# A decoder layer in fp32 on one core: small products as fp32r passes of high and low parts, normalization on ScalarE, another order of turns

**Profiler page.** How to read it: one execution, slowest core, us unless ns; L and a number is a source line. 1 busy time by engine, 2 the same in 40 slices (tenths; PEclk the granted TensorE clock), 3 DMA queues, 4 the chain that set the end, 5 groups by cost and what they waited for, 6 DMA issues and landing times.

```text
span 997.4 us, 22252 instructions
## 1 busy us (share of the span) xinstructions
PE 950.3 (95%) x7840; PEld 934.4 (94%) x7840; DVE 874.8 (88%) x2388; ACT 404.3 (41%) x1102; POOL 520.3 (52%) x702
## 2 busy tenths in 40 slices
PE   5588999999999999999999999999999999999897
PEld 3577999999999999999999999999999999999886
DVE  2488899999999999999999999999999999999883
ACT  2434344334344443434444343444444344443231
POOL 4056555455456555545654554565455456545540
PEclk9899999999999999999999999999999999999999
DMA  6410100111110011111001111100111110000000
GB/s 157 150 54 27 28 13 26 38 38 38 37 36 10 26 36 36 36 36 36 12 24 36 36 36 36 36 15 22 36 36 36 36 36 18 19 11 11 11 23 22
DMA packets 42050, 35.24 MB, mean 35 GB/s; under 512 B 12936, under 2 KB 41760, under 8 KB 42016
## 3 DMA queue, kind: packets, MB, share of 16 engines
q1 hardware_dynamic: 42016, 34.79, 11.3%
HBM read 26.39 MB, written 8.39 MB: 35 GB/s over the span
## 4 chain that ended last, share of the span: by engine, by line
PE 87%; DVE 7%; SPq 2%; DMA 1%; issue 1%; POOL 1%; ACT 0%; POOLq 0%; DVEq 0%; ACTq 0%
PE pH L724 17%; PE pH L742 17%; PE pV L495 9%; PE pA L495 8%; PE pB L495 7%; PE pC L495 5%; PE pD L495 4%; PE pH L727 3%; PE pE L495 2%; PE pB L614 2%; PE pB L618 2%; PE pB L578 1%; PE pD L578 1%; PE pC L578 1%; PE pE L578 1%; SPq L292 1%
## 5 line engine op out<-in xcount | busy, mean ns | idle before, releaser
L424 POOL TENSOR_TENSOR ve<-mv,eps_xattn 128x2 f32<-128x2 f32 x96 | 19.2, 200 | 287.1 <-DVE mv L979 287.1
L426 POOL TENSOR_TENSOR rstd<-ve,half 128x2 f32<-128x2 f32 x192 | 144.7, 754 | 15.0
L975 DVE BATCH_NORM_STATS2 st<-work 128x6 f32<-128x256 f32 x384 | 144.6, 418 | 6.6
L724 PE MATMUL pH<-x2T_hi,w_hi 128*128 128x256 f32 x512 | 149.0, 291 | 0.9 <-DVE work L1155 0.9
L742 PE MATMUL pH<-w_hi,hid_hi 128*128 128x256 f32 x512 | 147.0, 287 | 0.0
L742 PE MATMUL pH<-w_lo,hid_hi 128*128 128x256 f32 x512 | 144.4, 282 | 0.0
L742 PE MATMUL pH<-w_hi,hid_lo 128*128 128x256 f32 x512 | 144.3, 282 | 0.0
L724 PE MATMUL pH<-x2T_lo,w_hi 128*128 128x256 f32 x512 | 143.1, 280 | 0.0
L724 PE MATMUL pH<-x2T_hi,w_lo 128*128 128x256 f32 x512 | 142.9, 279 | 0.0
L986 DVE TENSOR_SCALAR work<-work,mv,rstd 128x256 f32<-128x256 f32 x256 | 122.3, 519 | 3.3 <-POOL rstd L426 2.3
L897 ACT ACTIVATE hid_hi<-pH 128x512 fp32r<-128x512 f32 x128 | 76.3, 596 | 109.8 <-PE pH L727 109.8
(11 more groups left out here) (212 smaller groups left out, 2970.1 us busy)
## 6 DMA issues: line engine op xcount, KB each, us to landing
x_sb<-in_x SPq DMA_DIRECT2D x32, 256.0 KB, 2.7
xT_sb<-in_xT SPq DMA_DIRECT2D x32, 256.0 KB, 2.9
out<-work SPq DMA_DIRECT2D x32, 256.0 KB, 2.2
ctx_sb<-in_ctxT SPq DMA_DIRECT2D x32, 120.0 KB, 3.0
work<-in_w1T SPq DMA_DIRECT2D x1, 1024.0 KB, 11.9
work<-in_w2T SPq DMA_DIRECT2D x1, 1024.0 KB, 14.4
work<-in_basisT SPq DMA_DIRECT2D x1, 256.0 KB, 3.9
work<-in_WqT SPq DMA_DIRECT2D x1, 256.0 KB, 5.0
```

The costliest lines, as they stand in the source:

```text
L426: pool.tensor_tensor(rstd[k][:, :], ve[k][:, :], half[:, :], ALU.pow).then_inc(s_rstd[k], 1)
L724: pe.matmul(pH[f % 2][:, cols(n, S)], lhs, rhs, start=(m == 0), stop=False)
L975: t = dve.bn_stats(st[k][:, c, :], src[:, c, :])
```

**Timings so far.**

| | before |
|---|---|
| median of 3 runs | 998.04 us (996.43 to 998.17) |
| profiled execution: time, span of the core | 999.11 us, 997.4 us |
| busy over the span: TensorE, its weight load | 950.3 us (95%), 934.4 us (94%) |
| VectorE, ScalarE, GpSimd | 874.8 us (88%), 404.3 us (41%), 520.3 us (52%) |
| chain of waits that ended last | TensorE 87%, VectorE 7% |
| mean granted TensorE clock | 0.994 |

**Task.**

```python
x = LN(x + retention(x))      # q, k, v, o weights = basis @ coeffs.T, 64 channels
                               # scores * decay**(distance-1), no softmax
x = LN(x + xattn(x, ctx))     # a = softmax(causal(x Wq Wk^T x^T / 16)) (x Wv) + x ; h = LNg(a)
                               # c = softmax(h Wcq Wck^T ctx^T / 16) (ctx Wcv) + h   ; h = LNg(c)
                               # relu(LNg(relu(h W1 + b1) + h)), LNg with gamma and beta
x = LN(x + ffn(x))            # p = softmax(x rw^T + rb); top 4 of 16 blocks of 64 hidden units kept
                               # relu(x w1^T + b1) masked by block, then @ w2^T + b2
```

**Modification.**

1. The six fp32 products run as three fp32r passes each (for the values and the logits the high and low weights lie side by side in one pass, and a second pass adds the low part of the data). This needs high and low parts of x, of the keys, of q and k, of G for all tokens and of h, which ScalarE, VectorE and GpSimd write. The plain copies G, x1T and x2T go.
2. The six normalizations move from VectorE's `tensor_scalar` to ScalarE's `activation(Identity, scale, bias)`; GpSimd forms the bias with two more small operations.
3. In the routing, a copy and a mask computation on VectorE go; the mask comes out of the transposed marks by a Relu, with the large factor in `expand`.
4. The lists of turns are new on every engine; the first and last turns therefore have lags of up to 8 in place of 5.
5. Preparation: the biases are loaded once instead of twice and broadcast when read, sequence 1 is loaded earlier, and the low parts of the feed-forward weights are written by GpSimd.

```diff
     "tensor": [
-        ("qkv", 0), ("zt", 2), ("g", 1), ("mt", 4), ("cs", 2), ("sc", 0), ("h0", 4), ("cpt", 2),
-        ("s", 1), ("cpv", 2), ("ret", 0), ("v", 1), ("h1", 4), ("pt", 1), ("h2", 4), ("out1", 0),
-        ("x2t", 3), ("z3t", 2), ("pv", 1), ("h3", 4), ("ctx", 0), ("w1", 2), ("y0", 4), ("lg", 3),
-        ("x1t", 0), ("y1", 4),
+        ("ctx", 2), ("w1", 4), ("lg", 5), ("y1", 6), ("x1t", 2), ("zt", 3), ("y0", 6), ("qkv", 1), ("g", 2),
+        ("cs", 3), ("mt", 5), ("h0", 5), ("sc", 1), ("cpt", 3), ("s", 2), ("h1", 5), ("cpv", 3), ("v", 2),
+        ("ret", 1), ("pt", 2), ("x2t", 4), ("h2", 5), ("out1", 1), ("pv", 2), ("z3t", 3), ("h3", 5),
     ],
     "scalar": [
-        ("x1t", 1), ("ctx", 1), ("lg", 4), ("zt", 2), ("qkv", 0), ("mt", 4), ("g", 1), ("cs", 2),
-        ("cx", 0), ("cpt", 2), ("h0", 4), ("ret", 0), ("s", 1), ("v", 1), ("h1", 4), ("pt", 1),
-        ("h2", 4), ("z3t", 2), ("x2t", 3), ("h3", 4),
+        ("ln1", 2), ("ctx", 2), ("cx", 1), ("ln2", 3), ("x1t", 2), ("zt", 3), ("lg", 5), ("ln4", 4), ("qkv", 1),
+        ("g", 2), ("mt", 5), ("cs", 3), ("cpt", 3), ("h0", 5), ("s", 2), ("ln5", 4), ("v", 2), ("ret", 1),
+        ("h1", 5), ("pt", 2), ("x2t", 4), ("ln3", 3), ("h2", 5), ("z3t", 3), ("ln6", 6), ("h3", 5), ("xs", 0),
     ],
     "vector": [
-        ("sc", 0), ("h0", 4), ("s", 1), ("cpv", 2), ("ret", 0), ("ln5", 3), ("v", 1), ("ln3", 2),
-        ("pt", 1), ("h1", 4), ("out1", 0), ("h2", 4), ("z3t", 2), ("ln6", 5), ("pv", 1), ("h3", 4),
-        ("x2t", 3), ("ln1", 0), ("w1", 2), ("x1t", 0), ("ln2", 1), ("lg", 3), ("ln4", 2), ("tk", 3),
-        ("ctx", 0), ("y1", 4), ("cs", 1), ("g", 0), ("x2sum", 2), ("cpt", 1),
+        ("h0", 5), ("cpv", 3), ("v", 2), ("ret", 1), ("h1", 5), ("pt", 2), ("x2t", 4), ("out1", 1), ("h2", 5),
+        ("z3t", 3), ("pv", 2), ("h3", 5), ("w1", 3), ("lg", 4), ("x1t", 1), ("ctx", 1), ("zt", 2), ("tk", 4),
+        ("y1", 5), ("qkv", 0), ("cs", 2), ("g", 1), ("x2sum", 3), ("cpt", 2), ("sc", 0), ("s", 1),
     ],
     "gpsimd": [
-        ("x2sum", 3), ("cpv", 2), ("cx", 0), ("ln3", 2), ("out1", 0), ("ln5", 3), ("pv", 1),
-        ("w1", 2), ("ln4", 2), ("ln2", 1), ("y1", 4),
+        ("x2sum", 6), ("y1", 8), ("cx", 3), ("cpv", 5), ("ln5", 6), ("ln3", 5), ("out1", 3), ("pv", 4),
+        ("xs", 2), ("w1", 5), ("ln4", 5), ("ln2", 4),
     ],
...
                 after(pool, s_mv[k], b + 1)
-                pool.tensor_tensor(ve[k][:, :], mv[k][:, :, 1], eps[:, :], ALU.add).then_inc(s_ve[k], 1)
-                after(pool, s_ve[k], b + 1)
-                pool.tensor_tensor(rstd[k][:, :], ve[k][:, :], half[:, :], ALU.pow).then_inc(s_rstd[k], 1)
+                pool.tensor_tensor(ve[k][:, :], mv[k][:, :, 1], eps[:, :], ALU.add).then_inc(s_norm[k], 1)
+                after(pool, s_norm[k], b * NORM + 1)
+                pool.tensor_tensor(rstd[k][:, :], ve[k][:, :], half[:, :], ALU.pow).then_inc(s_norm[k], 1)
+                after(pool, s_norm[k], b * NORM + 2)
+                pool.tensor_tensor(scaled[k][:, :], mv[k][:, :, 0], rstd[k][:, :], ALU.mult).then_inc(s_norm[k], 1)
+                after(pool, s_norm[k], b * NORM + 3)
+                pool.tensor_tensor(shift[k][:, :], scaled[k][:, :], minus[:, :], ALU.mult).then_inc(s_norm[k], 1)
...
             def qkv(b, par):
-                ready(pe, b, ("rounded", ROUNDED["qkv_w"]))
-                pe.wait_ge(s_xT[par], loads(b, par))
+                ready(pe, b, ("rest", REST["qkv_lo"]))
+                after(pe, s["xl"], b + 1)
                 after(pe, s["x1p"], b)
-                product(pA[:, 0:S], [(qkv_w[:, k, 0:2 * CH], xT_sb[par][:, k, :]) for k in range(KC)])
-                for c in range(TC):
-                    mm = product(pA[:, S + CH * c:S + CH * c + CH],
-                                 [(xT_sb[par][:, k, cols(c)], qkv_w[:, k, 2 * CH:3 * CH]) for k in range(KC)])
+                terms = []
+                for k in range(KC):
+                    terms += split(qkv_w[:, k, 0:QV], qkv_w[:, k, QL:QL + QV], x_hi[:, k, :], x_lo[:, k, :])
+                product(pA[:, 0:S], terms)
+
+                for c in range(TC):
+                    at = S + QV * c
+                    for k in range(KC):
+                        pe.matmul(pA[:, at:at + QV], x_hi[:, k, cols(c)], qkv_w[:, k, QV:QL], start=(k == 0),
+                                  stop=False)
+                        mm = pe.matmul(pA[:, at:at + CH], x_lo[:, k, cols(c)], qkv_w[:, k, QV:QV + CH], start=False,
+                                       stop=(k == KC - 1))
                 mm.then_inc(s["qkv_mm"], 1)
 
...
             def sc(b, par):
-                after(pe, s["v"], b + 1)
-                product(pA[:, 0:256], [(kT[:, P:S], qT[:, :])])
-                product(pA[:, 256:384], [(kT[:, 0:P], qT[:, 0:P])]).then_inc(s["sc_mm"], 1)
+                after(pe, s["qk"], b + 1)
+
+                product(pA[:, 0:256], [(k_hi[:, P:S], q_both[:, :]), (k_lo[:, P:S], q_both[:, :])])
+                product(pA[:, 256:384], [(k_hi[:, 0:P], q_both[:, 0:P]), (k_lo[:, 0:P], q_both[:, 0:P])])\
+                    .then_inc(s["sc_mm"], 1)
...
                 for c in range(KC):
-                    product(pV[:, SC * c:SC * c + SC],
-                            [(McT[:, k, cols(c)], ctx_sb[par][:, k, :]) for k in range(KC)])
+                    terms = []
+                    for k in range(KC):
+                        terms += split(Mc_hi[:, k, cols(c)], Mc_lo[:, k, cols(c)], ctx_hi[:, k, :], ctx_lo[:, k, :])
+                    product(pV[:, SC * c:SC * c + SC], terms)
...
-                terms = []
-                for k in range(KC):
-                    terms += split(G_hi[:, k, :], G_lo[:, k, :], x1T_hi[:, k, :], x1T_lo[:, k, :])
-                for n, (lhs, rhs) in enumerate(terms):
+                def scores(tokens, keys):
+                    terms = []
+                    for k in range(KC):
+                        terms += split(G_hi[:, k, tokens], G_lo[:, k, tokens], x1T_hi[:, k, keys], x1T_lo[:, k, keys])
+                    return terms
+
+                for n, (lhs, rhs) in enumerate(scores(slice(P, S), slice(0, S))):
...
-                for k in range(KC):
-                    mm = pe.matmul(pB[:, 256:384], G[:, k, :], x1T[:, k, :], start=False, stop=(k == KC - 1))
+                first = scores(slice(0, P), slice(0, P))
+                for n, (lhs, rhs) in enumerate(first):
+                    mm = pe.matmul(pB[:, 256:384], lhs, rhs, start=False, stop=(n == len(first) - 1))
                 mm.then_inc(s["s_mm"], 1)
...
             def cs(b, par):
-                after(pe, s["hT"], b + 1)
-                after(pe, s["Vc"], b + 1)
-                for c in range(TC):
-                    mm = product(pC[:, SC * c:SC * c + SC],
-                                 [(hT[:, k, cols(c)], N_sb[par][:, k, :]) for k in range(KC)])
+                after(pe, s["hTl"], b + 1)
+                after(pe, s["Vcl"], b + 1)
+                for c in range(TC):
+                    terms = []
+                    for k in range(KC):
+                        terms += split(hT_hi[:, k, cols(c)], hT_lo[:, k, cols(c)], N_hi[par][:, k, :], N_lo[par][:, k, :])
+                    mm = product(pC[:, SC * c:SC * c + SC], terms)
...
-                for c in range(TC):
-                    mm = product(pE[:, NBLK * c:NBLK * c + NBLK],
-                                 [(x2T[:, k, cols(c)], rw_sb[:, k, :]) for k in range(KC)])
+
+                for c in range(TC):
+                    at = 2 * NBLK * c
+                    for k in range(KC):
+                        pe.matmul(pE[:, at:at + 2 * NBLK], x2T_hi[par][:, k, cols(c)], rw_both[:, k, :],
+                                  start=(k == 0), stop=False)
+                        mm = pe.matmul(pE[:, at:at + NBLK], x2T_lo[par][:, k, cols(c)], rw_both[:, k, 0:NBLK],
+                                       start=False, stop=(k == KC - 1))
...
-                ready(act, b, ("fills", 6))
-                act.activation(qT[0:CH, :], pA[0:CH, 0:S], ACT.Copy)
-                act.activation(kT[0:CH, :], pA[CH:2 * CH, 0:S], ACT.Copy)
-                act.activation(v_sb[:, :, 0:CH], pA[:, S:S + TC * CH].rearrange("p (t c) -> p t c", t=TC), ACT.Copy)\
-                    .then_inc(s["v"], 1)
+                ready(act, b, ("fills", 5))
+                act.activation(q_both[0:CH, :], pA[0:CH, 0:S], ACT.Copy)
+                act.activation(k_hi[CH:2 * CH, :], pA[CH:2 * CH, 0:S], ACT.Copy)
+                act.activation(k_hi[0:CH, :], pA[CH:2 * CH, 0:S], ACT.Copy)
...
+            def xs(b, par):
+                act.wait_ge(s_xT[par], loads(b, par))
+                after(act, s["qkv_mm"], b)
+                act.activation(flat(x_hi), flat(xT_sb[par]), ACT.Copy).then_inc(s["xh"], 1)
...
+                copy(flat(G_hi), pB[:, :], s["g_mm"], b + 1, s["G"])
...
             def zt(b, par):
                 after(act, s["zt_mm"], b + 1)
+                after(act, s["hTl"], b)
```

(173 more changed lines are left out.)

188 lines of the change are left out of this document (86 added, 102 removed).

**Predicted.** TensorE was taken to bound the steady stage; 1.2 us from the products and 0.3 us from the order made 1.5 us a round, 48 us in 32 rounds. With 2 us added for start and drain: 952 us, range 926 to 985.

**Effect.** Change in run time: +3.6%.

| | before | after |
|---|---|---|
| median | 997.25 us (4 runs) | 1033.95 us (1031.75 to 1035.25, 4 runs) |
| profiled execution: time, span | 999.11 us, 997.4 us | 1033.18 us, 1031.4 us |
| mean granted clock | 0.994 | 0.985 |
| round, from store to store in the steady stage | 29.05 us | 29.92 us |

The kernel is slower: the ratio is 1.0365, with a 95% interval of 1.0343 to 1.0388. In the thirteen runs of the kernel before that were made beside the experiments its median was 998.76 us (996.99 to 999.85); the experiments are compared with these.

What follows compares the result with a forecast made beforehand.

Steps and rivals of the forecast that it cites:

- What bounds the kernel: Steady stage: TensorE bounds it, busy 200.00 of 200 us, against 186.07 on VectorE.
- The cost of a narrow pass: TensorE's six changed products: 0.06 to 0.07 us per narrow fp32r pass, new stages 4.0 us, 1.2 us less a round.
- path to slower: TensorE's six stages: narrow fp32r passes cost 0.10 us, stages 5.75 us, kernel about 1008 us; chance of slower 0.09.
- start and drain: Before and behind the rounds: about 66 us, plus 2 us for one turn more and lighter loads.
- Narrow against wide: TensorE's fp32r passes: a 256-column pass starts every 0.12 us, a narrow one takes 0.06 to 0.07 us.
- The changes between kinds of stage: TensorE's order: first fp32r pass followed after 0.20 us, not 0.12; about 5 such changes for 9, 0.3 us a round.
- Off the path: Other engines per round: VectorE about 23 us, ScalarE about 19, GpSimd about 20; none reaches the new 27.6 us round.

**Why the prediction was wrong.**

**The main cause.** Four small products, of 16 to 128 moving columns, were fp32 matmuls, which the trace shows as two records each, about 0.10 to 0.11 us apart. As high and low parts they are three fp32r passes for a product (two for the router's logits), and each pass costs 0.11 us as well, because each comes with a load of its 128 weight columns, and these loads start 0.11 us apart. In ctx, cs and the first block of s that is three loads for two: 1.11 us more in each of 32 rounds. With only these four products as fp32 matmuls again the kernel took 1003.73 us instead of 1033.95. With one of them, the keys part of ctx, as fp32r passes in the old kernel, that kernel went from 998.76 to 1013.08 us. With half of the weight columns in the passes of cs, the passes were 0.06 us apart instead of 0.11 and the kernel took 1018.75 us instead of 1033.95.

**What bounds the kernel.** The prediction said TensorE in the steady stage, and that was right. It is busy in 200.00 of 200 us after the change too.

**The cost of a narrow pass: the step that failed.** The prediction took 0.06 to 0.07 us for a narrow fp32r pass, and from that a gain of 1.2 us a round, from one pair of starts, the matmuls of L615 at 512.97 and L616 at 513.03 us in the trace before. That is a gap between the starts of two matmuls, and the pace is set by the weight loads, which in the same trace started 0.10 to 0.12 us apart:

```profile
512.86 0.19 PEld L615 LDWEIGHTS pB<-causal_r,ident_r 128*128 128x128 f32 x1
512.98 0.19 PEld L616 LDWEIGHTS pB<-causal_r,ident_r 128*128 128x128 f32 x1
513.08 0.53 PEld L618 LDWEIGHTS pB<-x1T,G 128*128 128x128 f32 x4
```

The matmul of L615 had started only 0.11 us after its load began, held up behind a 256-column pass; that of L616 started 0.05 us after its own, and so the gap came out short. In the trace after, a run of narrow passes begins in the same way (the first two of cs start at 501.36 and 501.42) and then goes on at 0.11. The gap behind the second pass, 0.11 us, which the prediction put down to the fp32 stage that follows, was the narrow pass's own price. It also had the right price in hand, 0.10 us for fp32 records of 16 columns, and used it only for its path to slower: 5.75 us for the six stages. They took 5.97 us in the trace after, 5.21 before; at 4.0 us the term was 2 us a round too small. Of the 82 us between the 952 us of the forecast and the measured 1034 this step is an estimate of 63 us; the 0.3 us a round below is 10 us, and the rest is start and drain.

**Narrow against wide.** The prediction put wide passes at 0.12 us, and that held: the qkv stage fell from 1.70 to 1.52 us and sc (two passes for an fp32 matmul) from 0.58 to 0.41. With these two as fp32 again the kernel took 1045.68 us, 12 us more. An fp32 matmul of 256 columns is two records of about 0.215 us, three fp32r passes are 0.36 us; at 120 or 128 columns it is 0.20 to 0.22 against 0.33.

**The changes between kinds of stage.** The prediction counted 0.08 us for the first fp32r pass behind an fp32 or transposing stage, and 4 fewer such passes in the new order, 0.3 us a round. That gain did not come. The five changes behind fp32 and transposing stages are there, but the delay follows narrow fp32r passes too: in the trace after, the first wide pass behind those of s starts at 506.82 us and the next at 507.00. There are four such places in a round, so nine in all, as before. It is the other half of the early first pass: a run of narrow passes gains 0.05 us at its head and gives 0.05 to 0.08 us back behind it.

**Off the path.** The forecast of the work of the other engines was right in size, and it is worth nothing in the rounds: VectorE works 23.6 us of a round (157.59 of 200 us, times 29.92) where 23 was forecast, ScalarE 18.8 where 19 was, GpSimd 18.9 where 20 was. TensorE is busy all through that stretch, so the rounds wait for none of them.

**Start and drain.** The 2 us that the prediction added were too few. In the traces the first sum of y, VectorE's addition for the result of the first sequence, comes at 139.9 us instead of 130.8, and the rest behind the last is 0.9 us longer. The first y stands in the seventh turn in place of the fifth. With the four products in fp32 and with half of the weights in cs it came at 139.7 and 139.9 us, with one product split in the old kernel at 132.4; so it does not come with the narrow passes. What it comes with, the order, the preparation or the granted clock, was not taken apart by a run. The clock has a part in it: in the trace after it was 0.50 from 55 to 71 us, where the kernel before had 1.00, and the last section estimates about 5 us for that. The late start is why the kernel with the four products undone is not faster than before (1003.73 against 998.76 us), though its round is 0.2 us shorter: the two of its ten runs with a mean granted clock of 0.990 took 998.81 and 999.01 us, the other eight, at 0.970 to 0.983, took 999.87 to 1005.01. Only one of the ten left a trace, so where the clock was low in the others is not shown.

**What to carry to other kernels.**

Count TensorE's work in weight loads first: in a run of fp32 or fp32r passes with 128 weight columns each cost 0.10 to 0.11 us, whether it streamed 16 columns or 128. Three fp32r passes for an fp32 matmul paid at 256 moving columns (0.36 against 0.43 us) and lost at 120 and 128 (0.33 against 0.20 to 0.22); where two passes do, they were level at 16 columns (0.81 us for the logits either way). Check each product on its own. And take the price of an instruction from the middle of a run of its kind, never from the first one, whose load was hidden behind something else.

**What the runs showed of the hardware.**

At a granted clock of 1.00 the loads of fp32r weights start 0.11 us apart with 128 weight columns, nearly the 0.12 us of a 256-column pass, and 0.06 us apart with 64. The page "TensorE: Matmul & The Clock Gate" of the Trainium skill gives, in its section "Back-to-back issue gap", a sustained 81 ns for a matmul of 128 columns; here fp32r passes of 128 columns were 0.11 us apart, and the measurement decides. Its section "Weight-path perf modes — Fast Weight Load (FWL) and DoubleRow" lists no gain of the fast weight load for fp32, which agrees with the 0.10 to 0.11 us of the fp32 records here.

The granted clock fell in the start of the kernel after. The busy times by stretch there, and one behind it (clock in the third column from the right):

```profile
40.00:50.00 10.00, 9.18 (x70) 8.34 (x68) 5.99 (x14) 7.95 (x15) 5.01 (x4) 1.00 0.01 2
50.00:60.00 10.00, 7.12 (x43) 6.69 (x43) 5.17 (x16) 5.74 (x14) 8.27 (x13) 0.73 0.21 67
60.00:70.00 10.00, 9.53 (x46) 9.34 (x46) 3.56 (x9) 2.60 (x9) 4.13 (x4) 0.50 0.01 2
...
120.00:130.00 10.00, 10.00 (x87) 9.95 (x86) 8.76 (x22) 6.41 (x14) 6.64 (x11) 1.00 0.16 54
```

0.50 is the lower level, 1.2 GHz; the clock was 0.79 from 54 to 55 us and 0.50 from 55 to 71. From 51.9 us to 55.45, around the fall, TensorE stood idle twice, 2.9 of 3.5 us, while it waited for normalizations on ScalarE (idle time and releaser in brackets):

```profile
51.63 0.28 PE L520 MATMUL pV<-Wcv_hi,ctx_lo 128*120 128x256 f32 x1
53.33 0.66 PE L617 MATMUL pB<-ident,x 128*128 128x128 f32 x4 [1.42 <-ACT x L964]
55.45 1.09 PE L617 MATMUL pC<-ident,work 128*128 128x128 f32 x4 [1.46 <-ACT work L964]
```

The dip costs time, for TensorE is then what the start waits for. These are the twelve passes of g and of cs on the chain that ended last, first at 0.50 and a few turns later at 1.00 (start, duration):

```profile
59.37 2.72 PE pB L520 x12
62.09 2.46 PE pC L520 x12
...
141.25 1.52 PE pB L520 x12
142.77 1.29 PE pC L520 x12
```

At 0.50 a wide pass took 0.23 us and a narrow one 0.21, so the price of a narrow pass, that is of its weight load, about doubles too. From qkv to s TensorE's part of the chain is 10.9 us in that turn against 5.9 us at 1.00, an estimate of 5 us for this dip. The kernel before was granted 1.00 from 40 to 900 us. With the four products in fp32 again the clock was low too (0.50 from 20 to 30 us, 0.68 from 60 to 70, 0.51 from 80 to 90), so its first sum of y at 139.7 us doesn't show what the start takes at full clock. The longer rounds have nothing to do with it: the clock was 1.00 there. Whether those waits are what made the clock fall was not tried.
